# The last item of edges computed with nine chunks instead of fourteen

**Trace summary.** The page is one execution under the profiler, slowest core; times in us unless marked ns, Lnnn a source line. Parts: engine busy times, 40 slices in busy tenths (PEclk is TensorE's granted clock), DMA queues, the critical chain, the costliest instruction groups (busy, mean ns, idle before and its releaser), DMA issues.

```text
span 2090.3 us, 64985 instructions
## 1 busy us (share of the span) xinstructions
PE 1905.4 (91%) x20469; PEld 1821.7 (87%) x20469; DVE 1900.7 (91%) x5701; ACT 1540.0 (74%) x3797; POOL 1498.7 (72%) x1583
## 2 busy tenths in 40 slices
PE   7589999999999999999999999999999999999996
PEld 5588888889999898889898888888898898989895
DVE  8589999999999999999999999999999999999994
ACT  4367777777777777777777777777777777777773
POOL 1477777777777777777777777777777777777770
PEclk9899999999999999999999999999999999999997
DMA  6534344333444444444444444444444433333331
GB/s 198 168 112 118 114 120 120 121 120 121 121 121 121 121 121 120 121 121 120 121 121 121 120 121 121 121 120 121 120 121 120 120 121 120 121 121 121 120 97 13
DMA packets 156133, 250.93 MB, mean 120 GB/s; under 512 B 51776, under 2 KB 116416, under 8 KB 156096
## 3 DMA queue, kind: packets, MB, share of 16 engines
q1 hardware_dynamic: 105920, 147.62, 23.0%
q0 software_dynamic: 50176, 102.86, 17.2%
HBM read 236.51 MB, written 13.83 MB: 120 GB/s over the span
## 4 chain that ended last, share of the span: by engine, by line
POOL 70%; issue 24%; DVE 2%; DMA 1%; PE 1%; POOLq 0%; ACT 0%; SPq 0%; DVEq 0%; ACTq 0%
POOL gx L455 70%; DMA px<-x_in 1%; PE pag L539 1%; DVE pf L824 0%; DVE pst L839 0%; DMA gx<-xl_tab,edg 0%; DMA xl_tab<-pf 0%; DVE msg L1036 0%; PE pag L613 0%; DVE pmv L835 0%; POOLq L311 0%; POOLq L451 0%; PE pz L492 0%; POOLq L271 0%; PE pz L516 0%
## 5 line engine op out<-in xcount | busy, mean ns | idle before, releaser
L455 POOL DMA_INDIRECT gx<-xl_tab,edg x1568 | 1491.0, 951 | 541.9 <-issue 541.9
L516 PE MATMUL pz<-w_e,ea 128*128 128x128 f32 x3136 | 560.9, 284 | 42.5 <-DMA gx<-xl_tab,edg 39.7
L516 PEld LDWEIGHTS pz<-w_e,ea 128*128 128x128 f32 x3136 | 444.3, 193 | 63.3 <-issue 62.1
L665 ACT ACTIVATE zr<-pz 128x512 f32<-128x512 f32 x448 | 242.1, 540 | 215.4 <-DVE pz L859 119.0
L718 ACT ACTIVATE m<-m 128x1792 f32<-128x1792 bf16 x112 | 399.1, 3563 | 0.0
L539 PE MATMUL pag<-msg,m 128*128 128x136 f32 x3136 | 387.7, 282 | 2.2 <-DVE msg L1036 2.2
L539 PEld LDWEIGHTS pag<-msg,m 128*128 128x128 f32 x3136 | 375.9, 192 | 2.4 <-DVE msg L1036 2.4
L518 PE MATMUL pz<-gx,ident 128*128 128x128 f32 x1792 | 348.0, 276 | 0.0
L525 PE MATMUL pz<-xrw,mt 128*128 128x128 bf16 x4704 | 338.0, 220 | 0.0
L865 DVE SCALAR_TENSOR_TENSOR zl<-pz,zr 128x512 f32<-128x512 f32 x448 | 274.9, 614 | 57.7 <-ACT zr L665 57.5
L525 PEld LDWEIGHTS pz<-xrw,mt 128*128 128x128 bf16 x4704 | 303.4, 99 | 5.5
(11 more groups left out here) (150 smaller groups left out, 2963.5 us busy)
## 6 DMA issues: line engine op xcount, KB each, us to landing
ea<-ea_t_in SPq DMA_DIRECT2D x112, 896.0 KB
gx<-xl_tab,edg POOLq DMA_INDIRECT x1568
xq<-x_in SPq DMA_DIRECT2D x112, 64.0 KB
xw<-x_in SPq DMA_DIRECT2D x112, 64.0 KB
out_rows<-ob SPq DMA_DIRECT2D x112, 64.0 KB
px<-x_in SPq DMA_DIRECT2D x33, 192.0 KB, 2.4
xl_tab<-pf SPq DMA_DIRECT2D x33, 192.0 KB, 2.2
drow<-dst_row_in SPq DMA_DIRECT2D x112, 56.0 KB
```

The lines of the kernel that those rows point to most:

```text
L455: pool.indirect_dma_start(out=gx[:, j, c, :], out_offset=None, in_=xl_tab, in_offset=bass.IndirectOffsetOnAxis(ap=edg[:, j, 0, c:c + 1], a ...
L516: pe.matmul(pz[:, q % 2, k], ea[:, (j - 1) % 2, (c0 + k) * P:(c0 + k + 1) * P], w_e[:], start=k == 0, stop=False)
L665: nc.scalar.activation(zr[:, c0:c0 + n], pz[:, q % 2, 0:n], ACT.Relu).then_inc(a_relu, 1)
```

**Old kernel.**

| what | value |
|---|---|
| median of the timed runs | 2087.2 us |
| the profiled execution's own time | 2092.07 us |
| its span in the trace | 2090.3 us |
| PE busy (TensorE matmul) | 1905.4 us, 91% |
| DVE busy (VectorE) | 1900.7 us, 91% |
| ACT busy (ScalarE) | 1540.0 us, 74% |
| POOL busy (GpSimd) | 1498.7 us, 72% |
| the 1,568 gathers, POOL, L455 | 1491.0 us busy, 541.9 us idle before them, by "issue" |
| chain that ended last | POOL 70%, issue 24%, DVE 2%, DMA 1%, PE 1% |
| mean granted TensorE clock | 0.985 |

**Reference program.**

```python
h = _layer_norm(x, ln1_w)
xl = (h @ lin_l_w.T + lin_l_b).reshape(n, h_heads, c)
xr = (h @ lin_r_w.T + lin_r_b).reshape(n, h_heads, c)
e = (edge_attr @ lin_edge_w.T).reshape(-1, h_heads, c)
z = jax.nn.leaky_relu(xl[src] + xr[dst] + e, NEG_SLOPE)
logits = jnp.einsum('ehc,hc->eh', z, att)
m = jax.lax.stop_gradient(jax.ops.segment_max(logits, dst, num_segments=n))
num = jnp.exp(logits - m[dst])
den = jax.ops.segment_sum(num, dst, num_segments=n)
msg = xl[src] * (num / den[dst])[..., None]
x = x + jax.ops.segment_sum(msg, dst, num_segments=n).reshape(n, d) + attn_bias
x = x + jax.nn.relu(_layer_norm(x, ln2_w) @ fc_w.T) @ proj_w.T
# and around it: x = _layernorm(x_in + x)
```

**Patch.** In the last item the five chunks that hold only padding are left out: GpSimd gathers nine chunks in it, and the first drain step computes z and the logits for nine. Its third group has one chunk in place of two, and its fourth group is gone; the wait for the third group counts the smaller number. Later the messages and the sums of that item cover nine chunks too. The stages that find the maxima (b) still cover 14 chunks. GpSimd's loop ends one round earlier, and its last round of four items is written out behind the loop.

```diff
+LAST = -(-(E - (G - 1) * EG) // P)                                   # 9
+LAST_GROUPS = [(c0, min(n, LAST - c0)) for c0, n in GROUPS if c0 < LAST]   # (0,4) (4,4) (8,1)
+LAST_HALVES = [(0, 8), (8, LAST - 8)]
...
-            def gathers(w, j, r):
+            def gathers(w, j, r, groups=GROUPS):
...
-                for q, (c0, m) in enumerate(GROUPS):
+                for q, (c0, m) in enumerate(groups):
...
-            items(pool, lambda w, j, r, lo, hi: gathers(w, j, r), 1)
+            pool.wait_ge(tables, 1)
+            more = pool.value_load(more_i[0:1, 0:1], min_val=0, max_val=MAX_ROUNDS - G // UN)
+            last_round = pool.snap(more + (G // UN - 1))
+            for w in range(PEEL):
+                gathers(w, w % UN, w // UN)
+            with pool.Fori(PEEL // UN, last_round) as r:
+                w0 = pool.snap(r * UN)
+                for j in range(UN):
+                    gathers(w0 + j, j, r)
+            w0 = pool.snap(last_round * UN)
+            for j in range(UN):
+                gathers(w0 + j, j, last_round, GROUPS if j < UN - 1 else LAST_GROUPS)
...
-            def z_start(w, j, r, q):
-                c0, n = GROUPS[q]
+            def z_start(w, j, r, q, groups):
+                c0, n = groups[q]
...
-                pe.wait_ge(gathered[(j - 1) % UN][q], in_slot(r, j, 1, UN, 16 * n))
+                pe.wait_ge(gathered[(j - 1) % UN][q], in_slot(r, j, 1, UN, 16 * GROUPS[q][1]) - 16 * (GROUPS[q][1] - n))
...
-            def sums(s):
-                for k in range(CH):
+            def sums(s, n):
+                for k in range(n):
...
+                groups = GROUPS if p else LAST_GROUPS
...
-                    sums((j - 3) % UN)
+                    sums((j - 3) % UN, CH if b else LAST)
...
-                if a:
-                    z_start(w, j, r, 3)
-                    z_end(w, j, 3)
+                if a and p:
+                    z_start(w, j, r, 3, groups)
+                    z_end(w, j, 3, groups)
...
-                if a:
-                    relu(w, 3)
+                if a and p:
+                    relu(w, 3, groups)
...
                     if a:
-                        act.wait_ge(v_att, group(w, 3))
+                        act.wait_ge(v_att, group(w, len(groups) - 1))
...
+                groups, m = (GROUPS if p else LAST_GROUPS), (CH if a else LAST)
...
                 if a:
-                    add_xl(w, j, 3)
-                    logits(w, j, 0)
+                    if p:
+                        add_xl(w, j, 3, groups)
+                    logits(w, j, 0, groups)
...
                 if a:
-                    leaky(w, 3)
-                    times_att(w, 3)
-                    logits(w, j, 1)
+                    if p:
+                        leaky(w, 3, groups)
+                        times_att(w, 3, groups)
+                    logits(w, j, 1, groups)
...
-                    V.tensor_tensor(msg[:, :, 0:HC], gx[:, (j - 2) % UN].rearrange("p c (h k) -> p (c h) k", k=HC),
-                                    exp_ps.unsqueeze(2).broadcast_to([P, CH * H, HC]), ALU.mult).then_inc(v_msg, 1)
+                    V.tensor_tensor(msg[:, 0:m * H, 0:HC], gx[:, (j - 2) % UN, 0:m].rearrange("p c (h k) -> p (c h) k", k=HC),
+                                    exp_ps[:, 0:m * H].unsqueeze(2).broadcast_to([P, m * H, HC]), ALU.mult).then_inc(v_msg, 1)
```

More of the change, by code:

```diff
@@ L51 @@
 assert G <= P and G % UN == 0 and G // UN > 2 and NP >= N + P and MAX_ROUNDS * UN < WT
+assert len(LAST_GROUPS) == 3 and LAST > 8 and SUMMED[-1] == 3
 ALU = mybir.AluOpType
@@ L518, in z_start, with z_end @@
                         pe.matmul(pz[:, q % 2, k], ident[:], gx[:, (j - 1) % UN, c0 + k], start=False, stop=False)
-            def z_end(w, j, q):
-                c0, n = GROUPS[q]
+            def z_end(w, j, q, groups):
+                c0, n = groups[q]
                 for k in range(n):
@@ L534, in flip @@
                 ins.then_inc(pe_mt, 1)
-            def sums(s):
-                for k in range(CH):
+            def sums(s, n):
+                for k in range(n):
                     ins = pe.matmul(aggr, m32[:, s, k], msg[:, k * H:(k + 1) * H].rearrange("p a b -> p (a b)"),
-                                    start=k == 0, stop=k == CH - 1)
+                                    start=k == 0, stop=k == n - 1)
                 ins.then_inc(pe_agg, 1)
@@ L545, in step @@
                 v, u = (j - 2) % 2, (j - 3) % 2
+                groups = GROUPS if p else LAST_GROUPS
                 if a:
                     pe.wait_ge(ea_loaded[(j - 1) % 2], in_slot(r, j, 1, 2, 16))
-                    z_start(w, j, r, 0)
+                    z_start(w, j, r, 0, groups)
                     pe.wait_ge(a_mt, done(w, 1, 2, 2))
                     pe.wait_ge(v_xlow, done(w, 1))
-                    z_end(w, j, 0)
+                    z_end(w, j, 0, groups)
                 if d:
@@ L561, in step @@
                 if a:
-                    z_start(w, j, r, 1)
-                    z_end(w, j, 1)
+                    z_start(w, j, r, 1, groups)
+                    z_end(w, j, 1, groups)
                 if p:
@@ L593, in step @@
                 if a:
-                    z_start(w, j, r, 2)
-                    z_end(w, j, 2)
+                    z_start(w, j, r, 2, groups)
+                    z_end(w, j, 2, groups)
                 if b:
@@ L655, in _, with relu @@
             act.wait_ge(consts, 11)
-            def relu(w, q):
-                c0, n = GROUPS[q]
+            def relu(w, q, groups):
+                c0, n = groups[q]
                 if not (isinstance(w, int) and w < 2):
@@ L689, in step @@
                 if a:
-                    relu(w, 0)
+                    relu(w, 0, groups)
                 if d:
@@ L694, in step @@
                 if a:
-                    relu(w, 1)
+                    relu(w, 1, groups)
                 if p:
@@ L718, in step @@
                     nc.scalar.activation(m32[:, (j - 1) % UN], m16[:, (j - 1) % UN].rearrange("p n c -> p c n")[:, 0:CH], ACT.Copy).then_inc(a_m32, 1)
-                    relu(w, 2)
+                    relu(w, 2, groups)
                 if p:
@@ L853, in _, with add_xl, leaky @@
             link(V.tensor_scalar(att_ps, att_b[:], 1.0 - SLOPE, None, ALU.mult))
-            def add_xl(w, j, q):
-                c0, n = GROUPS[q]
+            def add_xl(w, j, q, groups):
+                c0, n = groups[q]
                 dve.wait_ge(pe_z, group(w, q))
                 V.tensor_tensor(pz[:, q % 2, 0:n], pz[:, q % 2, 0:n], gx[:, (j - 1) % UN, c0:c0 + n], ALU.add).then_inc(v_sum, 1)
-            def leaky(w, q):
-                c0, n = GROUPS[q]
+            def leaky(w, q, groups):
+                c0, n = groups[q]
                 dve.wait_ge(a_relu, group(w, q))
@@ L867, in leaky, with times_att @@
                                        ALU.mult, ALU.add).then_inc(v_leak, 1)
-            def times_att(w, q):
-                c0, n = GROUPS[q]
+            def times_att(w, q, groups):
+                c0, n = groups[q]
                 dve.wait_ge(v_leak, group(w, q))
@@ L873, in times_att, with logits @@
                                 ALU.mult).then_inc(v_att, 1)
-            def logits(w, j, half):
-                c0, n = HALVES[half]
-                dve.wait_ge(v_att, group(w, 2 * half + 1))
+            def logits(w, j, half, groups):
+                c0, n = HALVES[half] if groups is GROUPS else LAST_HALVES[half]
+                dve.wait_ge(v_att, group(w, len(groups) - 1 if half else 1))
                 V.tensor_reduce(lg[:, (j - 1) % 2, c0 * H:(c0 + n) * H],
@@ L894, in step @@
                 if a:
-                    leaky(w, 0)
+                    leaky(w, 0, groups)
                 if p:
@@ L903, in step @@
                 if a:
-                    times_att(w, 0)
+                    times_att(w, 0, groups)
                 if b:
@@ L909, in step @@
                 if a:
-                    leaky(w, 1)
+                    leaky(w, 1, groups)
                 if b:
@@ L915, in step @@
                 if a:
-                    times_att(w, 1)
+                    times_att(w, 1, groups)
                 if p:
@@ L962, in step @@
                 if a:
-                    add_xl(w, j, 2)
-                    leaky(w, 2)
+                    add_xl(w, j, 2, groups)
+                    leaky(w, 2, groups)
                 if c:
@@ L977, in step @@
                 if a:
-                    times_att(w, 2)
+                    times_att(w, 2, groups)
                 if b:
```

**Forecast.** GpSimd's gathers, one every 1.25 us, set the pace up to the last item; savings of 6.3, 0.7 and 2.05 us in the drain steps sum to 9.0 us, giving 2078.2 us, range 2074.8 to 2082.2 us.

**Outcome.** New time over old: 0.9971, so close to no change.

The changed kernel takes 2080.51 us (median of 6 runs, 2079.05 to 2082.42) against 2086.99 us before (6 runs, 2085.51 to 2088.24). The ratio is 0.9971 with a 95% interval of 0.9961 to 0.9981: faster by 0.29%, about 6.1 us of 2087, with 4.0 to 8.1 us inside the interval. The two medians lie 6.5 us apart, which is within it.

A forecast was written before the change was run, and what follows sets the result against it.

The forecast's parts named there:

- All lies behind the eighth chunk of the last item: Nothing changes before item 111; any gain lies in the last 50 us, after that item's eighth chunk has landed.
- The first drain step saves 0.3 us up to the normalised rows and 6.3 us up to the messages of the item before the last: Without the fourth group nothing waits for the last gather; item 110's messages start at 2048.6 instead of 2054.88 us.
- The small reduction that is left: First drain step: 0.4 us allowed for it, on top of the second step's 2.55 us from normalised rows to messages.
- 5 x 1.25 us of gathers: Reading the prediction rejected: that the 6.3 us saved would be five gathers of 1.25 us as such.
- The messages of the last item save 0.7 us: Second drain step: its messages shrink to 9/14 of 2.02 us, saving 0.7 us.
- The sums of the last item save 2.05 us: Third drain step: item 111's sums shrink from 28 to 18 matmuls at 0.205 us each, saving 2.05 us.
- The clock in the drain can move the sum by one or two us: TensorE's drain matmuls run partly at the lower clock level, which can shift the saving one or two us either way.
- GpSimd's written-out last round may cost some tenths: Its code may come in late, costing some tenths of a us, as TensorE has no slack to the gathers there.
- A slower gather in the loop with its new bound, as the way to a slower kernel: Each gather at 1.26 instead of 1.25 us costs 15.7 us over 1,568, giving 2093.9 us; chance of slower 0.02.

**Why the prediction was right in its direction, and which term was off.**

The change took 0.29% off the time (2086.99 to 2080.51 us; ratio 0.9971, interval 0.9961 to 0.9981), where 9.0 us or 0.43% were forecast. The main cause is that the fourth group of the last item is no longer waited for and computed in the first drain step: 6.7 us of the 7.6 us that the traces show. (In the traces the kernels are compared over the end stretch, from TensorE's first matmul on the second group of the last item, the reference matmul, to the end of the span: 54.8 us before, 47.2 us changed.) With nothing but the gathers put back, so that all fourteen chunks were gathered and nine computed, the kernel kept the whole gain: ratio 0.997 (0.9957 to 0.9982). With nothing but the later messages and sums put back over fourteen chunks it kept it too, within the noise (0.9969), and the 6.7 us with it. With nothing but the gathers left out and all fourteen computed it kept less than half of it in the trace (3.4 of 7.6 us), at a ratio of 0.9983 (0.9974 to 0.9993).

- *All lies behind the eighth chunk of the last item.* Right, as far as the runs can tell. The span of the profiled execution fell by 11.1 us, of which 3.5 us stood ahead of the reference matmul. That is no evidence against it: the profiled execution of before was 5 us above its own median, and a gain of the loop of that size would have to come on top of the end stretch in the timed medians, which fell by 6.5 us where the end stretch fell by 7.6.
- *The first drain step saves 0.3 us up to the normalised rows and 6.3 us up to the messages of the item before the last.* Right: 0.4 and 6.7 us. The small reduction that is left cost about 0.1 us in place of the 0.4 us allowed for it, as the messages now start 2.66 us behind the normalised rows, against 2.55 us in the second step. The reason given was the removal of the wait and of the work together, and not 5 x 1.25 us of gathers, and the runs bear out both halves. TensorE stood still for 2.44 us in front of the fourth group, for a gather that had started 5.6 us earlier (2040.40 to 2045.98). All five chunks left out hold only padding, whose entries all name source node 0, so that each of their gathers fetches one row 128 times; between 2042 and 2044 us the packets of their queue took 135.4% of 16 engines' time for 0.12 MB, where those of the changed kernel's last two gathers took 24.0% for 0.13 MB. An ordinary gather, the eighth of the item, took at most 2.6 us from its start to the matmul that waited for it. At that pace, as an estimate, the last one would have been there at 2043.0, before TensorE came to wait for it at 2043.5. So the wait was, by this estimate, a price of these slow gathers of padding. Whether the repeated row makes them slow was not tried. TensorE then ran the group and what followed at half its clock (granted clock 0.50 from 2045.9 to 2051.2 us). Without that wait the group's 8 matmuls took 1.05 in place of 2.05 us. The time from the normalised rows to the messages fell by 6.3 us (8.97 to 2.66 us); 3.8 us of this were the wait and its clock, as the kernel that only left the gathers out shows (5.14 us), and 2.5 us the group's work on the three engines. The Trainium skill ("Perfetto Trace Analysis", section "DMA Instruction — SWDGE (GPSIMD)") says that the end shown for such an instruction is the end of descriptor generation, not of the data's way. The trace agrees: the last gather is shown as ended at 2041.35, its queue moved 0.12 MB between 2042 and 2044 us, and the matmul that waited for it started at 2045.98.
- *The messages of the last item save 0.7 us.* Right: 1.35 in place of 2.02 us.
- *The sums of the last item save 2.05 us.* This is the term that was mis-sized. It multiplied 10 matmuls by 0.205 us, the mean of a burst of 28 that had run partly at the lower and partly at the higher clock (0.50, then 0.69 on average). The matmuls that were dropped stood at the end of the burst, where the clock was coming back. The 18 that remained ran wholly at 0.50, at 4.45/18 = 0.247 us each: 1.30 us saved. And the clock, which came back 0.9 us behind them, had fallen again about 3.4 us later, so that the eight matmuls of the two-layer network for the last item took 2.07 in place of 1.16 us; before, it had stayed at 1.00 for 6.4 us, until they were done. Together the term brought 0.4 us and not 2.05. With the sums and messages alone put back over fourteen chunks, those eight matmuls returned to 1.16 us and the sums took 6.05 us.
- *The clock in the drain can move the sum by one or two us.* Right in size, and it made the gain smaller: of the 9.0 us forecast, 1.4 us are missing in the trace, and the sums' term and the network's matmuls alone are 1.66 us short (0.75 and 0.91), against 0.4 us more than forecast in the first step and 0.2 us of smaller losses elsewhere. The timed gain, 6.1 us, is another 1.5 us smaller; the trace's 7.6 us lies within its interval. That it is idle time of TensorE that lowers the clock there was shown by filling this idle time, in the changed kernel, with transposes whose results nobody reads: the granted clock from 2040 us on went from 0.71 to 1.00, the end stretch from 47.2 to 40.8 us, and the kernel took 2076.17 us, 0.9941 of before (0.9924 to 0.9958). The Trainium skill ("TensorE: Matmul & The Clock Gate", section "What's actually happening") says that a monitor in the chip halves TensorE's clock when it has not been busy lately. By that rule the filled kernel should stay at full clock, and its trace agrees, with 1.00.
- *GpSimd's written-out last round may cost some tenths.* No cost of that size was seen. The reference matmul waited 0.16 us for its gather in the changed kernel, 0.21 us before and 0.33 us in the kernel with all gathers put back.
- *A slower gather in the loop with its new bound, as the way to a slower kernel.* It did not come about: from the 101st to the 1,562nd gather they follow each other at 1.251 us on average in the changed kernel, and at 1.253 us before.

The timed ratio (6.1 us, 4.0 to 8.1) and the 7.6 us of the traces agree. What stays open is the size within that interval, and why the clock, once back, fell sooner behind the shorter sums: one trace of the stretch repeats only to about 1 us, since the clock comes back at a moment that moves (10.78 against 11.88 us for the same work of the second drain step in two kernels). How much the shorter sums bring is therefore not settled by times: with messages and sums put back over fourteen chunks the kernel took 2082.3 us, and with all gathers put back, where they stayed short, 2082.32 us.

**What to carry to other kernels.**

Where gathers set the pace of a loop, padding left out at its very end pays by what the drain (the steps behind the loop) had to wait for and do, not by the gathers' own cadence; read the drain's chain from the last real transfer on. Look also at what the padding's gathers fetch: here they all fetched one row and held the queue longer than real ones. Cost a shortened burst of matmuls by the clock of the matmuls that remain, not by the burst's mean, and look at what runs right behind it. And when a tail is a chain of short bursts with idle time between them, the granted clock in that stretch is worth a look of its own: here it was worth 6.4 us in the trace, where the change was worth 7.6, and 0.30% in the timed ratio (0.9971 to 0.9941), as much as the change itself.

**What the runs showed of the hardware.**

- Idle stretches of TensorE of 1.6 to 2.6 us between bursts, five of them in the changed kernel's drain, went with a mean granted clock of 0.71 over 37 us. Transposes of no use, 20 + 24 + 20 + 16 + 20 of them, put into these stretches, kept it at 1.00.
- The same gap does not always do the same. Behind 2.04 us of idle time and 15 short matmuls the network's 8 matmuls in the first drain step took 1.16 us in the changed kernel, and 2.08 us in the kernel with all fourteen chunks gathered and nine computed.
- The last gather of all took 5.6 us from its start to the matmul that waited for it (2040.40 to 2045.98), while the eighth gather of the same item, with six more behind it, took at most 2.6 us (from 2032.91 to 2035.51). In the two us before 2044, with only gathers of padding on their way, all of one row, the packets of the queue took 135.4% of 16 engines' time for 0.12 MB; for the last two gathers of the changed kernel it was 24.0% for 0.13 MB. Being last is not enough: the last gather of the changed kernel, with 64 real and 64 padding rows, had its data moved 2.3 us after its start (2030.70 to 2033.0). Whether the repeated row is the cause was not tried.
